# Second layer's two quantisations split in halves; raw weights, constants, first rows and row numbers handled in other stages

## The diff under test

- In the projections the first unit's matmuls run chunk by chunk as the weights are split; the block no longer waits for the last stores (the attention stage does, before its second sequence). The attention's row numbers are computed here, and the second layer's raw weights are loaded here in four transfers, into buffers that are unused until later (`heads` and `folded`).
- In attention no raw part is loaded; a part is split every 2 units, not every 4. The second layer's constants are made here and its first four row tiles loaded. Two of the four last copies of `outs` go to VectorE. One tile instead of two is peeled off the loop.
- In the second layer, smoothing, peak, scale, rate, rounding, clipping and turning take the gate half and the up half by instructions of their own, in a new order; the low-rank output now stands ahead of the up product. The copy of `folded` on GpSimd is gone.

```diff
@@ projections
+            def load_raw(u):
+                i, at = divmod(u - RAW_FROM, 8)
+                if at or not 0 <= i < RAW_LOADS:
+                    return
+                dst, name = ((raw["wide"], "wide_t"), (raw["gate_up"][:, 0], "gate_t"), (raw["gate_up"][:, 1], "up_t"), (raw["down"], "down_t"))[i]
+                sp.dma_start(dst, io[name].rearrange("(k p) c -> p k c", p=P)).then_inc(raw_loaded, 16)
...
-            for g in range(BANKS):
-                sp.wait_ge(stored[g], stores_before(STEPS + g))
...
+                three = ((x_hi, lo), (x_lo, hi), (x_hi, hi))
+                order = [(i, k) for i in range(3) for k in range(KT)] if u else [(i, k) for k in range(KT) for i in range(3)]
+                for i, k in order:
+                    if u == 0 and i == 0:
+                        pe.wait_ge(w_lo_made, k + 1)
...
+            once = [..., make_mask, turn_pages, count_slots, row_numbers, keep_rows]
@@ attention
+                if isinstance(tile, int) and (tile, unit) == (0, HK):
+                    for g in range(BANKS):
+                        sp.wait_ge(keep["stored"][g], 16 * (ROPED // BANKS * BPT + (STEPS - ROPED) // BANKS))
...
-                part = raw_part(i)
-                dve.wait_ge(w_loaded[i % 2], 16 * (i // 2 + 1))
+                part = part_of(raw[name], name, (which, k))
...
+            def keep_last_outs(tile, unit):
+                if not last_visit(tile, unit):
+                    return
+                dve.wait_ge(pv_done, unit_count(tile, unit) + 1)
+                for bank in range(OG // 2, OG):
+                    for half in range(2):
+                        dst, src = heads_of(bank, BPT - 2 + half, half)
+                        ins = nc.vector.tensor_copy(dst, src)
+                    ins.then_inc(outs_kept, 1)
@@ second layer, TensorE
-            in_order([(add_ffn, 0), (wide_high, 1), (down, 4), (wide_low, 1), (turn_quant, 2), (turn_x, 0), (gate_or_up(0), 2),
-                      (turn_hidden, 1), (gate_or_up(1), 2), (lora_out, 1), (turn_inter, 3)])
+            in_order([(add_ffn, 0), (wide_high, 1), (down, 4), (wide_low, 1), (turn_quant(0), 2), (turn_x, 0), (gate_or_up(0), 2),
+                      (turn_quant(1), 2), (turn_hidden, 1), (lora_out, 1), (gate_or_up(1), 2), (turn_inter, 3)])
@@ second layer, ScalarE
-            in_order([(round_x, 2), (weigh_best, 1), (keep_quant, 2), (split_x, 0), (keep_hidden, 1), (gate_sigmoid, 2), (to_bf16, 1), (keep_inter, 3)])
+            in_order([(round_x(0), 2), (weigh_best, 1), (round_x(1), 2), (keep_quant(0), 2), (split_x, 0), (keep_quant(1), 2), (keep_hidden, 1),
+                      (to_bf16, 1), (gate_sigmoid, 2), (keep_inter, 3)])
@@ second layer, VectorE
-            def peak_x(n):
-                u, b = n % UNROLL, n % 2
-                dve.wait_ge(smoothed, n + 1)
-                dve.wait_ge(up_smoothed, n + 1)
-                nc.vector.tensor_reduce(peak[:, u, :], smooth[:, b, :, :], AX.X, ALU.max, apply_absolute_value=True).then_inc(peaked, 1)
+            def peak_x(which):
+                def peak_one(n):
+                    u, b = n % UNROLL, n % 2
+                    dve.wait_ge((smoothed, up_smoothed)[which], n + 1)
+                    nc.vector.tensor_reduce(peak[:, u, which:which + 1], smooth[:, b, which, :], AX.X, ALU.max, apply_absolute_value=True)\
+                        .then_inc(peaked, 1)
+                return peak_one
...
-                (smooth_for_gate, 2), (smooth_for_up, 2), (make_silu, 3), (peak_x, 2), (scale_x, 2), (times_up, 3), (rate_x, 2), (bias_logits, 1), (await_logits, 1),
-                (clip_inter, 3), (take_best, 1), (await_best, 1), (make_x1, 0), (find_best, 1), (clip_quant, 2), (cast_best, 1), (smooth_inter, 3),
+                (smooth_for_gate, 2), (peak_x(0), 2), (scale_x(0), 2), (rate_x(0), 2), (smooth_for_up, 2), (peak_x(1), 2), (scale_x(1), 2), (rate_x(1), 2),
+                (make_silu, 3), (bias_logits, 1), (await_logits, 1), (times_up, 3), (take_best, 1), (clip_quant(0), 2), (await_best, 1), (clip_inter, 3),
+                (find_best, 1), (clip_quant(1), 2), (cast_best, 1), (make_x1, 0), (smooth_inter, 3),
```

More of the change, by code:

```diff
@@ L101, in in_steps, with raw_weights, projections_phase @@
                 stage(step - lag)
-def projections_phase(nc, io, keep, dram):
+def raw_weights(keep):
+    wide = KT * WIDE
+    early = keep["heads"][:, :, :, :].rearrange("p h j t -> p (h j t)")
+    return {"wide": early[:, 0:wide].rearrange("p (k c) -> p k c", c=WIDE),
+            "down": early[:, wide:wide + INTER // P * HID].rearrange("p (k c) -> p k c", c=HID),
+            "gate_up": keep["folded"][:, :, :].rearrange("p t c -> p (t c)").rearrange("p (w k c) -> p w k c", w=2, k=KT)}
+def projections_phase(nc, io, keep, dram, raw):
     with ExitStack() as ctx:
@@ L185, in projections_phase @@
         wo_summed = sem("p_wo_summed")
-        stored = [sem(f"p_stored{i}") for i in range(BANKS)]
+        stored = keep["stored"]
+        zero_made = sem("p_zero_made")
+        eps_made = sem("p_eps_made")
+        slots_counted = sem("p_slots_counted")
+        rows_step = sem("p_rows_step")
+        raw_loaded = sem("p_raw_loaded")
         first_loaded = sem("p_first_loaded")
         block = ctx.enter_context(nc.Block())
-        SMALL_LOADS = 8
+        SMALL_LOADS = 9
+        RAW_LOADS = 4
         ANGLE_STEPS = 14
         LAST = (BLOCKS - 1) * UNITS_OF
+        RAW_FROM = 6 * UNITS_OF + 10
         def stores_before(u):
@@ L303, in project @@
                 hi, lo = w_of[p % 2][:, 0], w_of[p % 2][:, 1]
-                if t == 0:
+                if t == 0 and p:
                     pe.wait_ge(w_lo_made, (p + 1) * KT)
@@ L312, in project @@
                     pe.wait_ge(crossed_made, u - ROPED + 1 - BANKS)
[L313 to L316, removed]
+                three = ((x_hi, lo), (x_lo, hi), (x_hi, hi))
[3 more added lines that the diff above has]
+                        pe.wait_ge(w_lo_made, k + 1)
+                    ins = nc.tensor.matmul(proj[u % BANKS][:, :], three[i][0][:, t, k, :], three[i][1][:, k, :],
+                                           start=((i, k) == order[0]), stop=((i, k) == order[-1]))
                 ins.then_inc(proj_done, 1)
@@ L579, in _ @@
                 pool.wait_ge(rows_counted, b + 1)
+            for g in range(BPT):
+                pool.iota(slot_i[g * PSIZE:(g + 1) * PSIZE, :], [[0, 1]], base=0, channel_multiplier=1).then_inc(slots_counted, 1)
+                pool.wait_ge(slots_counted, g + 1)
             pool.wait_ge(ident_zero, 1)
@@ L666, in attention_phase @@
         new_probs_t = sb("new_probs_t", [P, QUADS, P])
[L667 to L673, removed]
+        heads = keep["heads"]
+        value_rows = keep["value_rows"]
         rows_now = sb("rows_now", [P, BPT, CH], U32)
@@ L700, in attention_phase @@
         folded_kept = sem("a_folded_kept")
-        w_loaded = [sem(f"a_w_loaded{i}") for i in range(2)]
+        experts_counted = sem("a_experts_counted")
+        lang_loaded = sem("a_lang_loaded")
+        constant_step = sem("a_constant_step")
+        x_loaded = sem("a_x_loaded")
         scales_loaded = sem("a_scales_loaded")
@@ L714, in attention_phase @@
         parts += [("gate_up", (which, k)) for which in range(2) for k in range(0, KT, 2)]
[L715 to L722, removed]
+        IN_HEADS = KT + IT
         def part_of(tile_of_name, name, at):
@@ L729, in part_at @@
         def part_at(tile, unit, behind):
-            if not isinstance(tile, int):
+            if not isinstance(tile, int) or tile:
                 return None
-            after = tile * UNITS + unit - FIRST_PART - behind
-            return after // PART_EVERY if after >= 0 and after % PART_EVERY == 0 and after // PART_EVERY < len(parts) else None
+            i, odd = divmod(unit - HK - behind, 2)
+            return i if not odd and 0 <= i < len(parts) else None
         K_LOADS = NPP + 3
@@ L755, in seq_of, with last_visit, heads_of @@
             return tile * BPT + unit // HK
+        def last_visit(tile, unit):
+            return isinstance(tile, int) and tile == TILES and unit == -1
+        def heads_of(bank, b, half):
+            dst = heads[:, :, :, b * SEQ:(b + 1) * SEQ].rearrange("p (n i) j t -> p n i j t", i=OG)[:, :, bank]
+            return dst, outs[:, bank, half * 2 * P:(half + 1) * 2 * P].rearrange("p (n j t) -> p n j t", n=HK // OG, j=REP)
         def pair_count(tile, unit):
@@ L800, in load_weights, with load_x @@
             def load_weights(tile, unit):
[L801 to L810, removed]
-                    sp.dma_start(dst, io[name] if name == "lora_t" else io[name].partition_broadcast(P)).then_inc(loaded, 16)
-            pipeline(sp, TILES, UNITS, [(load_keys, 0), (load_new_values, 0), (load_weights, 0)], peeled=2)
+                if not isinstance(tile, int) or tile:
+                    return
```

(178 more changed lines are left out.)

143 lines of the change are left out of this document (46 added, 97 removed).

## The computation

```python
q, k = rope(rmsnorm(x @ Wq.T, wq)), rope(rmsnorm(x @ Wk.T, wk)); v = x @ Wv.T
probs = softmax(where(valid, q @ concat(k_cache[table], k).T * SCALE, -1e30))
x = x + (probs @ concat(v_cache[table], v) @ Wo.T) @ w_ternary
gates = top2_softmax(x @ Wr.T + language_bias)             # 8 experts
x2 = bf16(x @ W.T + 2 * (gates * (x @ A)) @ B)
def dynamic_quant(x, inv_smooth):
    xs = x * inv_smooth
    scale = maximum(max(abs(xs), axis=-1) / 127, 1e-8)
    return clip(round(xs / scale), -127, 127), scale
qg, sg = dynamic_quant(x2, inv_gate); qu, su = dynamic_quant(x2, inv_up)
gate_out = (qg @ w_gate.T) * sg * s_wgate; up_out = (qu @ w_up.T) * su * s_wup
qi, si = dynamic_quant(bf16(clip(silu(gate_out) * up_out, -10, 10)), inv_inter)
out = x + (qi @ w_down.T) * si * s_wdown
```

## Baseline

| quantity | us |
|---|---|
| median of three runs | 2136.98 |
| profiled execution, its own time | 2140.75 |
| its span in the trace | 2138.8 |
| projections, up to the first instruction of attention | 627.2 |
| attention, up to the first instruction of the second layer | 1304.9 |
| second layer | 206.7 |

### Its profile

How to read it: one execution, slowest core, us unless ns; L and a number is a source line. 1 busy time by engine, 2 the same in 40 slices (tenths; PEclk the granted TensorE clock), 3 DMA queues, 4 the chain that set the end, 5 groups by cost and what they waited for, 6 DMA issues and landing times. The chain is left out here.

```text
span 2138.8 us, 47112 instructions
## 1 busy us (share of the span) xinstructions
PE 2062.6 (96%) x14352; PEld 1799.5 (84%) x14352; DVE 1285.6 (60%) x3939; ACT 1337.5 (63%) x3346; POOL 621.8 (29%) x828
## 2 busy tenths in 40 slices
PE   7999999999979899999999999999999999997997
PEld 5888888888858798898898898898898898886775
DVE  2587877777756555555555555555555555555886
ACT  4388888888866565665666665566566566563443
POOL 0067667666641121122122122122122122110000
PEclk9999999999989999999999999999999999999998
DMA  6744443333478788888887887888887888840111
GB/s 173 192 137 127 124 113 108 104 100 104 115 209 298 248 260 253 278 260 253 278 261 253 276 259 254 278 262 252 275 265 250 273 268 252 267 138 25 50 50 35
DMA packets 344659, 426.61 MB, mean 199 GB/s; under 512 B 32049, under 2 KB 279729, under 8 KB 344562
## 3 DMA queue, kind: packets, MB, share of 16 engines
q1 hardware_dynamic: 307312, 293.08, 46.0%
q0 software_dynamic: 36288, 132.14, 18.2%
q10 hardware_dynamic: 962, 0.25, 0.1%
HBM read 370.68 MB, written 54.67 MB: 199 GB/s over the span
## 5 line engine op out<-in xcount | busy, mean ns | idle before, releaser
L978 PE MATMUL scores<-k_seq,q_seq 128*128 128x288 f32 (+1 forms) x2048 | 564.2, 398 | 17.3 <-DVE top L865 13.3
L920 ACT ACTIVATE probs_t<-cached_t 128x512 f32<-128x512 f32 x512 | 305.7, 597 | 411.4 <-PE cached_t L988 411.3
L1007 PE MATMUL outs<-probs_t,v_seq 128*128 128x128 f32 x4096 | 543.5, 276 | 0.3 <-ACT heads L955 0.3
L1007 PEld LDWEIGHTS outs<-probs_t,v_seq 128*128 128x128 f32 x4096 | 497.4, 192 | 1.8 <-ACT heads L955 0.6
L871 DVE RECIPROCAL inverse<-total 128x1 f32<-128x1 f32 x512 | 83.9, 164 | 574.7 <-PE scores L978 573.7
L978 PEld LDWEIGHTS scores<-k_seq,q_seq 128*128 128x128 f32 x2048 | 352.8, 192 | 79.2 <-DVE top L865 16.5
L912 ACT ACTIVATE probs<-scored,top 128x544 f32<-128x544 f32 x512 | 380.2, 743 | 17.1 <-DVE top L865 17.1
L865 DVE CUSTOM_DVE_ANT_0 scored<-scores,mask_rows 128x544 f32<-128x544 f32 x512 | 361.1, 705 | 0.0
L988 PE MATMUL cached_t<-ident,probs 128*128 128x128 f32 x2048 | 308.8, 273 | 0.0
L988 PEld LDWEIGHTS cached_t<-ident,probs 128*128 128x128 f32 x2048 | 255.2, 141 | 53.3 <-issue 3.3
L837 POOL COPY rows_now<-value_rows 128x4 uint32 (+1 forms) x63 | 12.7, 201 | 914.9 <-PE outs L1007 480.6
(11 more groups left out here) (163 smaller groups left out, 2418.7 us busy)
## 6 DMA issues: line engine op xcount, KB each, us to landing
k_seq<-in_k_turned SPq DMA_DIRECT2D x1024, 128.0 KB, 2.5
q_kept<-staged SPq DMA_DIRECT2D x128, 256.0 KB, 2.3
q_seq<-q_kept SPq DMA_DIRECT2D x64, 512.0 KB, 5.6
mask_rows<-mask_rows_kept SPq DMA_DIRECT2D x64, 272.0 KB, 4.6
v_seq<-in_w_turned SPq DMA_DIRECT2D x48, 256.0 KB, 3.6
v_kept<-staged SPq DMA_DIRECT2D x128, 64.0 KB, 2.3
v_seq<-in_wo_turned SPq DMA_DIRECT2D x16, 512.0 KB, 4.0
k_kept<-staged SPq DMA_DIRECT2D x32, 256.0 KB, 2.3
```

Source lines behind the costliest of these rows:

```text
L920: nc.scalar.activation(probs_t[:, unit % 2, 0:CH, :], cached_t[:, :, :], ACT.Copy).then_inc(cached_kept, 1)
L978: ins = nc.tensor.matmul(scores[:, low:high].rearrange("p (j t) -> p j t", t=PSIZE), q_seq[par][:, h, :], k_seq[par][:, first:last, h, :], ...
L1007: ins = nc.tensor.matmul(outs[:, i, quad * P:(quad + 1) * P], v_seq[par][:, c, h * D:(h + 1) * D], probs_t[:, unit % 2, c, :], start=(c == ...
```

## Expected

TensorE was taken to bound projections and attention, a loop through all engines the second layer. Gains and losses, 8 + 2 + 2.5 + 1 + 1 + 3 - 3 + 1 = 15.5 us, gave 2121 us, 2111 to 2130 eight times in ten.

## Timing with the edit

Run time went down by 0.62%.

The changed kernel took 2124.01 us (four runs, 2123.3 to 2124.4) against 2137.74 us (four runs, 2134.2 to 2138.63): faster by 13.7 us, ratio 0.9938 with an interval of 0.9921 to 0.9956.

The account below looks back on a forecast made before the run.

Parts of the forecast that it names:

- the raw weights: Attention's early units: with the second layer's weights loaded long before, VectorE's waits for them go, about 8 us gained.
- the row numbers: Attention's start: VectorE's first score no longer waits until page numbers are in and converted, 2 us gained.
- the last copies: End of attention: the last copies are shared with VectorE, 1 us gained.
- Attention's start without waiting for the last stores: Attention's start no longer waits until the last store has landed, 2.5 us gained.
- The first unit of the projections: Start of the projections: their first unit starts about 1 us earlier.
- The second layer's first sum: Second layer's start: with rows and constants there, the sum needs only one product, 3 us gained from 4.4.
- The second layer's loop: Second layer: no gain expected; the period goes from 11.27 to some 11.5 us, 3 us lost over 14 tiles.
- 1 us given back at the end: End of the second layer: the shorter chain there gives back 1 us.
- a short wait: Second layer's loop, TensorE: a short wait for the bf16 copy goes, given no size of its own.
- the low-rank output's wait behind the hidden rows' copy: Second layer's loop, TensorE: waits for up copy (0.68 us) and hidden copy (0.28 us), some 1.1 us with handovers.
- the extra turning of the up half: Second layer's loop, TensorE: the extra turning adds 0.4 us per tile.
- The strongest way to the other side: Denser splitting holds VectorE and the new order costs 1.5 us per tile, 24 against 18 gained: 2143 us; slower 0.03.

## Afterwards

### Why the prediction was right, and where it was not

The time was forecast at 2121 us and is 2124.0 us, with the direction right. The main cause of the gain was named: in attention's early units VectorE, which serves its instructions in order, stood waiting for raw weights of the second layer to land, with the next score's maximum behind that wait and TensorE behind the maximum. With the raw weights' loads and their splitting at the old pace put back alone, the kernel took 2133.7 us, 9.7 of the 13.7 us, where 8 were forecast for them. With the same transfers repeated in attention and nobody waiting for them, it took 2124.0 us, so not the traffic but the wait was the cost. Point by point:

- Attention (forecast: 8 us for the raw weights, 2 for the row numbers, 1 for the last copies). Right in kind, and too small. The stage became 15.9 us shorter. TensorE's idle time in its first 173 us fell by 10.7 us, near the 10 forecast. The lower clock behind idle time was not in the sum: up to the first output product TensorE was also busy 1.7 us less for the same work, at a granted clock of 0.90 before and 0.92 after. At the stage's end, with two engines copying, the pause before the output product fell from 2.44 to 1.54 us, and the product itself, which I had not counted, from 5.38 to 3.71 us. The share of the row numbers was not run by itself, but TensorE's wait between the stage's first two groups of scores fell from 2.97 to 0.82 us, 2.15 us where 2 were forecast.
- Attention's start without waiting for the last stores (forecast 2.5 us): right. From the beginning of ScalarE's last copy in the projections to the first score it was 3.9 us before and 1.6 us after.
- The first unit of the projections, begun as its weights arrive (forecast 1 us): TensorE's first matmul started at 9.54 us, not 11.11, and the first unit's result was taken at 14.70, not 16.30 us. The last copy of the stage came 0.9 us earlier, so part of the 1.6 us was lost on the way; where was not looked into.
- The second layer's first sum, no longer behind the constants' load (forecast 3 us): 3.2 us.
- The second layer's loop (forecast: 11.5 us per tile, 3 us lost, 1 us given back at the end). This is the step that was mis-sized. The kernel with the old loop and all else as changed took 2114.1 us: the new loop cost 9.9 us, not 2, at 11.82 us per tile against 11.18.

  The forecast's sum for a tile was 1.02 us and a short wait off, 1.1 us on for the low-rank output's wait behind the hidden rows' copy, and 0.4 us on for the extra turning of the up half. The first holds: the wait of 1.02 us for the quantised rows is gone. The low-rank output's wait was right in kind and measured 0.90 us. The 0.4 us were not there: the up half was turned before too, and TensorE was busy for 10.20 us per tile before and 10.24 after. Missing was a wait of 0.69 us: the new order puts the residual's sum (x1) behind the up half's clipping on VectorE, and the turning of x on TensorE, with the gate product behind it, waits for that sum. -1.02 + 0.90 + 0.69 is 0.57 us, and the tile became 0.55 us longer. Moving the sum forward gave 5.3 us, and turning the up half before the gate product another 14.4. The end gave nothing back: from the last turning of x to the end it was 37.4 us before and 38.1 after.

So two errors nearly cancelled, and that the total came within 3 us is partly luck: outside the loop the change brought 2137.7 - 2114.1 = 23.6 us where 17.5 were forecast, and in the loop, its end included, it lost 9.9 where 2 were. The strongest way to the other side, by which the new order would cost more than all else gives, had the loop's danger in it, at 1.5 us per tile; the measured cost was 0.55 us per tile above the kernel before and 0.64 above the old loop beside the other edits.

The Trainium skill, on the page "PSUM — Partial Sum Buffer", section "Engine vs sequencer instructions", says that the queues of ScalarE, VectorE and GpSimd are strict FIFO. The trace agrees for VectorE: the score's maximum at 734.59 us in the kernel before came right behind the part that had waited 7.14 us, though TensorE had had its score done for some 7 us. The page "Perfetto Trace Analysis" of the Trainium skill, section "Optimizing Scalar/DVE Operations", says that where these engines are not saturated but cause bubbles elsewhere, "breaking up instructions may allow work to be completed sooner". The runs agree with the "may": broken up, the tile went to 11.82 us in one order and to 10.68 us in another, from 11.18 us unbroken, which ran in one order only.

### What to carry to other kernels

A wait for a transfer in the middle of an in-order engine's work holds up everything behind it, even where its bytes cost nothing, as here. When the profile names that engine as the one awaited, look at what it was waiting for itself, and load such side data in an earlier stage. In this loop over all engines, splitting an instruction in two lost or gained time by what was put between and behind the halves. Walk the new order of each engine once and note for each function when its input is ready, above all for work of the next tile that has been moved back. Before booking time for an added instruction, count whether the engine's work per tile really grows. And where the rows behind an idle stretch show a lower clock, add what the matmuls lose by it to the idle time itself.

### What the runs showed of the hardware

After a pause, the same work on TensorE can take half as long again. The 64 matmuls of attention's last output product, by stretch, of before and of after. The columns are the stretch, its length, busy us and instructions of TensorE, its weight loads, VectorE, ScalarE and GpSimd, the granted clock, the share of the DMA engines, and GB/s.

```profile
1923.60:1926.10 2.50, 0.07 (x4) 0.00 (x0) 0.00 (x0) 2.32 (x8) 0.00 (x0) 1.00 0.00 0
1926.10:1931.50 5.40, 5.38 (x64) 5.14 (x64) 0.00 (x0) 0.00 (x0) 0.00 (x0) 0.68 0.00 0
```

```profile
1907.10:1908.70 1.60, 0.06 (x5) 0.00 (x1) 1.42 (x4) 1.21 (x4) 0.00 (x0) 1.00 0.00 0
1908.70:1912.40 3.70, 3.70 (x64) 3.47 (x64) 0.00 (x0) 0.00 (x0) 0.00 (x0) 1.00 0.00 0
```

Before, the pause was 2.4 us and the granted clock behind it 0.68 on average, so part of the product ran at 1.2 GHz and it took 5.38 us. The fall came late: for 1 us after the pause the granted clock was still 1.00, and in the three us after that 0.50 to 0.56. After, the pause was 1.5 us, the clock stayed at 2.4 GHz and the product took 3.71 us; the same 64 matmuls at 818 us of the kernel before, behind a pause of 0.35 us, took 3.71 us too. Sharing the copies with VectorE thus gave 0.9 us by itself and 1.7 us by the clock. In the five experiments, which all keep this edit, pause and product measured 1.54 and 3.71 us each time.
